# Another order of row maxima in the first attention and of operand loads in the second, in a gated transformer block on one core

**Trace summary.** One profiled execution on the slowest core, in us unless ns is written; L12 is line 12 of the kernel. 1 busy time (PEld: TensorE's weight loads), 2 busy tenths in 40 slices (PEclk: granted clock), 3 DMA queues, 4 the chain that ended last, 5 costly groups with the idle time before them and its releaser, 6 DMA issues. The chain is left out here.

```text
span 1332.1 us, 27916 instructions
## 1 busy us (share of the span) xinstructions
PE 1197.3 (90%) x9678; PEld 1034.4 (78%) x9678; DVE 763.0 (57%) x1759; ACT 543.7 (41%) x930; POOL 516.4 (39%) x698
## 2 busy tenths in 40 slices
PE   1998869998899975999779999999999999999992
PEld 0444437776677753999779999999999999999991
DVE  4677647785566675999634545444454545445441
ACT  1566641112342423777524443444444344444430
POOL 4433112221011151333221555555655556555544
PEclk9999979999999987999989999999999999999997
DMA  7511110004746434111157788888988888898822
GB/s 207 199 41 42 22 40 1 0 0 109 171 132 158 108 80 152 31 37 36 42 194 295 266 288 274 285 283 267 307 277 287 265 292 279 273 302 282 285 26 25
DMA packets 92932, 221.74 MB, mean 166 GB/s; under 512 B 15297, under 2 KB 64441, under 8 KB 92474
## 3 DMA queue, kind: packets, MB, share of 16 engines
q1 hardware_dynamic: 68986, 192.01, 42.9%
q0 software_dynamic: 19712, 24.79, 9.3%
q10 hardware_dynamic: 4160, 4.00, 1.0%
HBM read 197.75 MB, written 24.12 MB: 167 GB/s over the span
## 5 line engine op out<-in xcount | busy, mean ns | idle before, releaser
L2290 PE MATMUL ps<-xt,wring 128*128 128x160 f32 x3072 | 441.3, 300 | 0.7 <-ACT xt L2223 0.7
L2290 PEld LDWEIGHTS ps<-xt,wring 128*128 128x128 f32 x3072 | 422.8, 191 | 7.7 <-issue 6.6
L2157 DVE TENSOR_TENSOR gt<-ps,sil 128x384 f32<-128x384 f32 x128 | 71.0, 555 | 324.0 <-ACT sil L2230 324.0
L2107 POOL DMA_INDIRECT out<-za,to_a x64 | 103.7, 1620 | 204.0 <-DVE zq L2188 93.0
L2230 ACT ACTIVATE sil<-ps 128x480 f32<-128x480 f32 x128 | 73.2, 572 | 259.8 <-PE ps L2290 259.8
L121 PE MATMUL ps<-w_hi,gt_hi 128*128 128x256 f32 x384 | 115.3, 300 | 0.0
L121 PE MATMUL ps<-w_lo,gt_hi 128*128 128x256 f32 x384 | 108.4, 282 | 0.0
L121 PE MATMUL ps<-w_hi,gt_lo 128*128 128x256 f32 x384 | 108.4, 282 | 0.0
L2245 ACT ACTIVATE gt_hi<-gt 128x384 fp32r<-128x384 f32 x128 | 67.0, 524 | 95.6 <-DVE gr L2158 95.6
L416 DVE TENSOR_REDUCE qpad<-ps 128x2 f32<-128x512 f32 x128 | 83.4, 685 | 26.6 <-PE ps L596 26.0
L2110 POOL DMA_INDIRECT out<-zq,to_b x64 | 85.6, 1337 | 19.5 <-issue 19.5
(11 more groups left out here) (264 smaller groups left out, 2471.5 us busy)
## 6 DMA issues: line engine op xcount, KB each, us to landing
wring<-in_experts SPq DMA_DIRECT2D x148, 768.0 KB, 5.7
w2x<-in_experts SPq DMA_DIRECT2D x32, 768.0 KB, 7.7
wring<-in_experts SPq DMA_DIRECT2D x16, 576.0 KB, 6.4
ks<-k_dram SPq DMA_DIRECT2D x24, 256.0 KB
qs<-q_dram SPq DMA_DIRECT2D x24, 256.0 KB
k_dram<-kparts SPq DMA_DIRECT2D x8, 512.0 KB, 2.9
q_dram<-qparts SPq DMA_DIRECT2D x8, 512.0 KB, 3.3
ctx_t<-in_ctx_t ACTq DMA_DIRECT2D x6, 512.0 KB, 3.9
```

The source lines that it names most:

```text
L2107: pool.indirect_dma_start(a["out"], bass.IndirectOffsetOnAxis(ap=to_a[:, s % 2:s % 2 + 1], axis=0), za[:, s, :], None, compute_op=ALU.add) ...
L2157: dve.tensor_tensor(gt[:, s % 2, f, :], up[:, :, 0:P], sil[:, h, :, 0:P], ALU.mult)
L2290: ins = pe.matmul(ps[:, UP + 2 * h + n, f * CAP:(f + 1) * CAP], w1[s % RING][:, d, c:c + P], xt[:, s, d, :], start=(d == 0), stop=(d == 1))
```

**Timings so far.**

| | us |
|---|---|
| median of 3 runs | 1333.73 (1330.9 to 1335.73) |
| the profiled execution, its own time | 1333.79 |
| its span, first to last instruction | 1332.1 |
| first attention, 41 to 179 us of the span | 138 |
| first experts, 179 to 310 | 131 |
| second attention, 310 to 520 | 210 |
| routing, 520 to 681 | 161 |
| experts, 681 to 1332 | 651 |

**Computes.**

```python
# first attention, per batch
logits = einsum('bhqd,bhkd->bhqk', Q, Kh) + b + MASK_VALUE * (1 - valid)
out = einsum('bhqk,bhkd->bhqd', softmax(logits), Vh)
# second attention, per batch
k, v = split(src @ W_src.T + b_src);  q = tgt @ W_tgt.T + b_tgt      # both masked
scores = where(src_mask == 0, -inf, einsum('bthd,bshd->bhts', q, k) / sqrt(32))
x = x + tanh(g) * (concat([tgt, softmax(scores) @ v]) @ W_out.T + b_out)
```

**Patch.** First attention: the 16 maxima of a batch stand 5, 3, 3 and 5 to the groups of PE's list, where they stood 4, 4, 4 and 4. DVE's list follows: six maxima stand ahead of the output steps and five behind them, and within them one maximum stands in each gap. The count of instructions is the same.

Second attention, for batches c from 2 on: SP issues the stack of keys directly behind the store of the keys; the store of the queries comes behind that; the stack of the queries then waits for the row of maxima of batch c-1 (`row_in` at 16 c). Batches 0 and 1 keep their order.

```diff
-                for h in range(4):
+                for h in range(6):
                     next_maximum(h)
                 of_last(take_sums, 0)
                 of_last(take_out, 0)
-                next_maximum(4)
+                next_maximum(6)
                 of_last(add_out, 0)
...
                 maximum(2)
                 maximum(3)
+                maximum(4)
 
                 all_scores(1)
+                maximum(5)
                 if not first:
                     turn_out(b - 1, 0)
-                maximum(4)
-                maximum(5)
+                maximum(6)
                 values(b, s, 0)
-                maximum(6)
                 maximum(7)
...
                 store(c, s, k_lo, kparts, k_out, g.k_dram)
-                store(c, s, q_lo, qparts, q_out, g.q_dram)
-                if not (isinstance(c, int) and c < 2):
+                if isinstance(c, int) and c < 2:
+                    store(c, s, q_lo, qparts, q_out, g.q_dram)
+                else:
                     sp.wait_ge(sc_ready, 8 * (c - 1))
                     apart(sp)
                 stack(c, s, k_out, g.k_dram, ks, (0, 0, 1), k_in, c, 97)
+
+                if not (isinstance(c, int) and c < 2):
+                    store(c, s, q_lo, qparts, q_out, g.q_dram)
+                    sp.wait_ge(row_in, 16 * c)
+                    apart(sp)
                 stack(c, s, q_out, g.q_dram, qs, (0, 1, 0), q_in, B, 96)
```

More of the change, by code:

```diff
@@ L463, in body @@
                 of_last(take_out, 0)
-                next_maximum(4)
+                next_maximum(6)
                 of_last(add_out, 0)
-                next_maximum(5)
+                next_maximum(7)
                 of_last(statistics, 0)
-                next_maximum(6)
-                next_maximum(7)
+                next_maximum(8)
                 of_last(take_sums, 1)
                 of_last(take_out, 1)
-                next_maximum(8)
+                next_maximum(9)
                 of_last(add_out, 1)
-                next_maximum(9)
+                next_maximum(10)
                 of_last(statistics, 1)
-                for h in range(10, 13):
-                    next_maximum(h)
+                next_maximum(11)
+                next_maximum(12)
                 if ahead2:
@@ L686, in body @@
                 all_scores(2)
+                maximum(8)
                 if not first:
                     turn_out(b - 1, 1, ahead2)
-                maximum(8)
                 maximum(9)
@@ L692, in body @@
                 maximum(10)
-                maximum(11)
                 if ahead:
@@ L697, in body @@
                 all_scores(3)
+                maximum(11)
+                maximum(12)
                 if ahead2:
                     turn1(b + 2, s, 1)
-                maximum(12)
+                values(b, s, 2)
                 maximum(13)
-                values(b, s, 2)
                 maximum(14)
```

**Effect.** Faster: a run takes 0.54% less time than it did.

The changed kernel takes 1325.2 us in the median of 16 runs (1319.76 to 1331.86); the kernel before, in as many runs beside it, 1332.94 (1325.56 to 1336.92). The ratio is 0.9946, 95% interval 0.9927 to 0.9965: faster by 4.7 to 9.7 us. A second set gave 1325.93 against 1333.75, ratio 0.9943 (0.9924 to 0.9963). The prediction was 1328.3, 1321.5 to 1334.5, faster with 0.62.

The account below looks back on a forecast made before the run. PE, running its list in order, was taken to set the pace in both attentions through its stalls. 1333.8 - 5.6 (second attention) + 0.1 (first attention) = 1328.3 us, range 1321.5 to 1334.5.

Parts of the forecast that it names:

- The row of maxima: Second attention: the row lands 1.95 us after issue instead of 5.33, ending the waits of batches 1 to 5.
- The rule weighed against it: Second attention: DMA engines alternate between queues packet by packet, so the row escapes SP's backlog; saving 0 instead of 5.6 us.
- The rival built on it: Second attention: the row lands no sooner and the 12.0 us of waits stay; total 1333.9 us, chance 0.09.
- The size of that term: Second attention: removing PE's waits for the row in batches 1 to 5 saves 5.6 us.
- Batch 6: Second attention: its 2.69 us row wait goes but counts for nothing, as PE stands again until DVE's `ut`.
- SP's wait: Second attention: SP's new wait for `row_in` costs nothing while the query stack has 4 us of cover.
- The rival of the late queries: Second attention: query stack reaches the maxima passes 0.7 us late in six batches, 4.2 in all; 1332.5 us, chance 0.07.
- The four groups: First attention: groups of a batch take 4.43, 4.16, 4.16, 4.43 us, making each batch 0.23 us shorter.
- Batch 0: First attention: without output steps it gets only the losses of the outer groups, 1.5 us.
- The lone maximum: First attention, PE: a single maximum costs 0.32 us, as dear as a pair; the uncertain term.
- The rival of the hidden lone maximum: First attention: a lone maximum costs half a pair, 0.16, winning 5.7 us more; total 1322.5 us, chance 0.20.
- The slower end: First attention: groups of three give nothing back, seven batches lose 1.53 us each; total 1338.9 us, chance 0.08.

Follow-up runs that it names:

- wait_no_order: Kernel before, plus only the query stack's wait for the row of maxima; stores and key stack in the old order: 1327.52 us, ratio 0.9956.
- order_no_wait: Kernel before with only the second attention's new order, key stack ahead of the query store, without the wait for the row: 1327.92 us, ratio 0.9964.
- maxima_only: Kernel before with only the first attention's part of the change (maxima 5, 3, 3, 5 and DVE's list): 1331.33 us, ratio 0.9995.
- pairs_first: Changed kernel with maxima 4, 4, 4, 4, all in pairs, and DVE's output steps later: 1318.74 us, ratio 0.9889.
- third_early: Changed kernel with batch 0 at 4, 4, 4, 4 and, in other batches' outer groups, the third maximum ahead of `values`: 1319.06 us, ratio 0.9884.
- loads_only: Kernel before with only the second attention's part of the change (SP's new order and wait): 1326.5 us, ratio 0.9961.
- changed_again: The changed kernel itself, run and profiled once more with the same instructions: 1325.93 us, ratio 0.9943.

**Why the prediction came out right, and where its terms were off.**

The direction and the range held. The two terms were both too small, and the forecast of 1328.3 lies 3.1 us above the median. The forecast's direction came from the second attention alone; the first, put at nothing (+0.1), won 4.0 by the traces. In all the forecast had 5.5 us won, where the traces show 10.7 and the timed runs 7.7, so that it came as near as it did is in part luck.

**The row of maxima** (predicted: lands 1.95 after its issue, waits of batches 1 to 5 go, batches 0 and 7 keep theirs). Right, row by row: 2.03, and 3.6 left in two waits. wait_no_order and order_no_wait show that the cause is the stack that stood ahead of it.

**The rule weighed against it.** The Trainium skill, "DMA: Bandwidth & Descriptors", section "Queues, rings and completion order", has the engines take turns between queues. By that alone the row would hardly be late behind a stack issued 0.34 us ahead of it; it took 5.23 us, and 2.03 with none, so that rule alone does not give these times. The rival built on it fell. Whether the row's data or its completion count waits there, no run tells.

**The size of that term** (predicted 5.6 from five waits). 6.7 at equal lengths of PE's matmuls. From batch 0's first `scores` to batch 5's it was 113.20 us and is 106.20, 7.0 less:

```profile
345.51 0.74 PE L1400 MATMUL ps<-qs,ks 98*128 98x256 f32 x4 [3.13 <-DMA qs<-nmt]
...
458.71 0.73 PE L1400 MATMUL ps<-qs,ks 98*128 98x256 f32 x4 [1.07 <-DMA qs<-nmt]
```

```profile
343.57 0.74 PE L1405 MATMUL ps<-qs,ks 98*128 98x256 f32 x4 [3.05 <-DMA qs<-nmt]
...
449.77 0.83 PE L1405 MATMUL ps<-qs,ks 98*128 98x256 f32 x4
```

The sum took the brackets, which count from the modelled end of `project_k`, 1.99 after its start. Without a wait `scores` begin 1.64 after it (406.97 - 405.33), that is 0.35 before that end: PE overlaps the two. So each wait cost some 0.28 more than its bracket on average, 1.4 us over five; the rest of the stage gave 0.3 back.

**Batch 6** (2.69 counted as nothing). Right: its `scores` came 2.66 us earlier against those of batch 5, and batch 7's 2.81 later, behind the `ut` wait of 3.53.

**SP's wait** (predicted to cost nothing with 4 us of cover). Right: the query stack goes at 405.19, the maxima passes begin at 414.98 and wait for no DMA. The rival of the late queries fell.

**The four groups** (predicted 4.43, 4.16, 4.16, 4.43). Measured 4.14, 4.09, 4.08, 4.36: the middle ones and the last right to 0.08, the first predicted 0.29 too long. The failed step is "the next `all_scores` stands behind it: 4.43". The fifth maximum came at 98.20 - 94.16 = 4.04 (4.11 in the sum), but `all_scores` began 0.10 behind it and not 0.32: in the timeline its first matmuls begin ahead of the maximum's second (98.30 and 98.32). In the fourth group, which ends in the same way, it stands 0.30 behind (93.86 and 94.16); why the two differ, no run tells. With 0.07 on each of the other three a batch won 0.74 in place of 0.23. From batch 1 to 7 that is 4.5 us where the sum had 1.4.

**Batch 0** (1.5 lost). 0.74, where the matmuls have equal lengths.

**The lone maximum** (0.32, the term called uncertain). Right: 0.30 to 0.32 in the changed kernel, as much as a pair. The rival of the hidden lone maximum fell, though its 1322.5 lies as near to the median (2.7 us) as the forecast (3.1): the groups of three took 4.09 and 4.08, not 3.7. The slower end fell with the middle groups.

**What stays open.** At equal lengths of PE's matmuls the two halves give 6.7 + 4.0 = 10.7 us, and the median gives 7.7 (4.7 to 9.7). The last section shows a cost that differs between executions of the same code, by several us and at several places. Of each kernel one execution has a trace, but most timed runs have their mean granted clock on record, and a part of the gap lies there. This clock averages 0.9652 over 25 runs of the changed kernel and 0.9667 over 58 of the kernel before, and the longer runs of a kernel are for the most part those with the lower clock (changed kernel: 1330.87 at 0.960, 1319.76 at 0.970). A straight line through these 83 runs, with 8 us for each 0.01, puts the changed kernel 8.7 us (7.7 to 9.7) below the kernel before at the same clock, an estimate. For maxima_only and the 33 runs beside it the same gives 2.1 (0.4 to 3.7) in place of 0.4. By this estimate a part of the first attention's gain is there in the timed runs too, but some 2 us of the 10.7 and of the 4.0 stay unexplained. The long matmuls of batch 0, at which the clock reads 1.00, do not show in it. Whether the changed order itself lowers the clock, or the runs fell that way, is not settled.

**What to carry to other kernels.**

A small DMA that an engine waits for is better issued ahead of the bulk than behind it, even on another queue: holding the bulk until the small one had landed cost nothing here, because the bulk had 9.8 us until its first use. Where two engines pass a bank back and forth, look at which of one's extra steps stand ahead of the work that the other needs, and put operations that cost as much alone as in pairs in pairs (2.0 us less by the stretches of pairs_first than in third_early, though the medians do not tell the two apart). A wait in a trace can hide more than its bracket, here 0.28 us each, since work that runs without a stop overlaps at its edges.

**What the runs showed that was not expected.**

PE's matmuls have one of two lengths at the start of a stage, and the same code reaches the shorter one at different times. The second `all_scores` of batch 0 in the kernel before and in loads_only, whose instructions are the same up to the second attention, and the third one in the changed kernel and in changed_again:

```profile
45.52 2.09 PE L610 MATMUL ps<-qt,kz 32*128 32x256 f32 x16
```

```profile
45.54 1.15 PE L610 MATMUL ps<-qt,kz 32*128 32x256 f32 x16 [0.19 <-ACT pt L519]
```

```profile
51.57 2.09 PE L609 MATMUL ps<-qt,kz 32*128 32x256 f32 x16
```

```profile
51.05 1.15 PE L609 MATMUL ps<-qt,kz 32*128 32x256 f32 x16
```

The longer length is nearly twice the shorter, as between the two levels of 1.2 and 2.4 GHz, though the granted clock reads 1.00 in all four of these stretches. The Trainium skill, "TensorE: Matmul & The Clock Gate", section "What's actually happening", says that the number of slow matmuls differs between runs of one kernel; the rows agree. The same shows at the start of the second attention (changed kernel, loads_only), behind equal waits of 2.08 and 2.09 in which PE stood still:

```profile
306.68 5.38 PE L1361 MATMUL ps<-ctx_t,wring 128*128 128x256 f32 x16 [2.08 <-PEq L710]
```

```profile
308.50 3.69 PE L1362 MATMUL ps<-ctx_t,wring 128*128 128x256 f32 x16 [2.09 <-PEq L711]
```

There the granted clock shows it: 0.50 from 308 to 310 us in the changed kernel, the level of 1.2 GHz, and 1.00 in loads_only (columns as the earlier trace rows):

```profile
308.00:310.00 2.00, 2.00 (x7) 1.53 (x6) 1.39 (x5) 0.21 (x1) 0.00 (x0) 0.50 0.04 12
```

```profile
308.00:310.00 2.00, 1.50 (x7) 1.38 (x8) 1.53 (x18) 1.38 (x2) 0.12 (x1) 1.00 0.07 10
```

Over the profiles of this study batch 0 of the first attention took 15.3 to 23.9 us, the first experts 122.2 to 125.7, the sixteen first matmuls of the second attention 3.69 or 5.38, and its last eight 1.99 to 3.65. A fifth place is batch 6 of the second attention, from the issue of its row to that of batch 7's (loads_only, third_early):

```profile
467.60:490.47 22.87, 15.43 (x120) 9.92 (x122) 16.94 (x18) 6.70 (x13) 9.01 (x5) 0.85 0.17 36
```

```profile
456.95:482.58 25.63, 18.97 (x120) 11.95 (x122) 16.92 (x18) 6.70 (x13) 9.01 (x5) 0.67 0.15 32
```

No instruction differs between the two there; the granted clock does, 0.85 against 0.67, and the stretch is 2.8 us longer. Behind the second attention the rest of the span took 808.9 us in changed_again and 811.5 in the changed kernel. So two profiles of one kernel lie 4.2 us apart (1325.21 and 1321.01) and two of third_early 4.9 (1316.09 and 1321.00), more than half of what the whole change moved.
